# Z gate's w3 products in two row tiles of 64 contraction rows, with a PSUM bank each and a second VectorE addition

**Profile.** The page is one execution under the profiler, slowest core; times in us unless marked ns, Lnnn a source line. Parts: engine busy times, 40 slices in busy tenths (PEclk is TensorE's granted clock), DMA queues, the critical chain, the costliest instruction groups (busy, mean ns, idle before and its releaser), DMA issues.

```text
span 964.9 us, 11929 instructions
## 1 busy us (share of the span) xinstructions
PE 951.7 (99%) x4085; PEld 765.7 (79%) x4085; DVE 705.2 (73%) x1224; ACT 492.1 (51%) x812; POOL 30.5 (3%) x42
## 2 busy tenths in 40 slices
PE   6999999999999999999999999999999999999997
PEld 5888888888888888888888888888888888888886
DVE  6677877678677787767877678766887578866765
ACT  4654456444555456444554455444554455455543
POOL 3000000000000000000000010000000000000000
PEclk9999999999999999999999999999999999999999
DMA  5221342213322233232332323323233222331112
GB/s 218 88 88 44 110 153 87 87 56 116 132 87 87 71 125 109 87 109 74 100 129 72 123 69 102 132 71 107 87 109 130 73 79 87 130 123 52 44 44 87
DMA packets 53378, 93.53 MB, mean 97 GB/s; under 512 B 5866, under 2 KB 38132, under 8 KB 53236
## 3 DMA queue, kind: packets, MB, share of 16 engines
q1 hardware_dynamic: 53344, 93.35, 28.7%
q10 hardware_dynamic: 20, 0.01, 0.0%
HBM read 44.05 MB, written 40.89 MB: 88 GB/s over the span
## 4 chain that ended last, share of the span: by engine, by line
PE 97%; DVE 1%; issue 1%; POOL 0%; ACT 0%; DMA 0%; POOLq 0%; DVEq 0%
PE bank L338 97%; DVE adjT_lo L597 0%; DVE hn_lo L601 0%; PE bank L352 0%; DVE h_last L683 0%; DVE cand L680 0%; DVE stats L606 0%; POOL w_rows L318 0%; DVE hf_lo L601 0%; POOL rstd L314 0%; PE bank L390 0%; DVE h_first L618 0%; DMA x_in<-in_x 0%; ACT cand L577 0%; DVE x_out L673 0%
## 5 line engine op out<-in xcount | busy, mean ns | idle before, releaser
L724 DVE TENSOR_TENSOR rh<-r_buf,hf 128x512 f32<-128x512 f32 x96 | 66.2, 690 | 142.6 <-ACT r_buf L552 141.8
L338 PE MATMUL bank<-adjT_hi,hn_hi 128*128 128x512 f32 x384 | 152.4, 397 | 0.3 <-DVE adjT_lo L597 0.3
L338 PE MATMUL bank<-adjT_lo,hn_hi 128*128 128x512 f32 x384 | 152.1, 396 | 0.0
L338 PE MATMUL bank<-adjT_hi,hn_lo 128*128 128x512 f32 x384 | 152.1, 396 | 0.0
L577 ACT ACTIVATE cand<-bank,gate_bias 128x512 f32<-128x512 f32 x96 | 66.1, 689 | 114.4 <-PE bank L338 114.4
L492 ACT ACTIVATE a_hi<-bank 128x512 fp32r<-128x512 f32 x96 | 57.0, 594 | 118.7 <-PE bank L338 118.7
L597 DVE TENSOR_TENSOR a_lo<-bank,a_hi 128x512 fp32r<-128x512 f32 x96 | 65.7, 685 | 54.8 <-ACT a_hi L492 54.8
L552 ACT ACTIVATE r_buf<-bank,gate_bias 128x512 f32<-128x512 f32 x96 | 66.2, 690 | 72.6 <-PE bank L338 72.6
L492 ACT ACTIVATE u_kept<-bank 128x512 f32<-128x512 f32 x96 | 57.4, 598 | 77.6 <-PE bank L338 77.6
L680 DVE TENSOR_TENSOR cand<-z_buf,cand 128x512 f32<-128x512 f32 x96 | 64.4, 671 | 35.6 <-ACT cand L577 34.1
L338 PEld LDWEIGHTS bank<-adjT_hi,hn_hi 128*128 128x128 f32 x384 | 72.3, 188 | 18.2 <-issue 0.5
(11 more groups left out here) (85 smaller groups left out, 1851.0 us busy)
## 6 DMA issues: line engine op xcount, KB each, us to landing
h_bounce<-h_blocks SPq DMA_DIRECT2D x47, 512.0 KB, 2.6
h_nodes<-h_bounce SPq DMA_DIRECT2D x188, 128.0 KB, 3.0
x_in<-in_x SPq DMA_DIRECT2D x16, 512.0 KB, 4.5
x_out<-x_in SPq DMA_DIRECT2D x16, 512.0 KB, 2.9
f_bounce<-f_blocks SPq DMA_DIRECT2D x15, 512.0 KB, 2.6
f_feats<-f_bounce SPq DMA_DIRECT2D x60, 128.0 KB, 3.1
out<-x_out SPq DMA_DIRECT2D x14, 512.0 KB, 2.8
w_rows<-in_L_gnn_w_w SPq DMA_DIRECT2D x3, 512.0 KB, 8.4
```

The source lines that it names most:

```text
L338: last = pe.matmul(dst[:, :], w, m, start=start and i == 0, stop=stop and i == len(passes) - 1, skip_group_check=onto)
L724: dve.tensor_tensor(rh[:, c, :], r_buf[:, c, :], hf[s][:, c, :], ALU.mult).then_inc(rh_ready, 1)
```

**Starting point.**

- median of 3 runs: 966.39 us (966.38 to 966.45)
- the profiled execution's own time: 966.73 us, span 964.9 us
- TensorE matmul busy: 951.7 us (99%), 4085 instructions
- TensorE weight load busy: 765.7 us (79%), 4085 instructions
- VectorE busy: 705.2 us (73%), 1224 instructions
- ScalarE busy: 492.1 us (51%)
- chain that ended last: TensorE 97%, VectorE 1%, issue 1%
- mean granted TensorE clock: 0.998 of full speed (2.4 GHz)
- one slot, 439.76 to 459.39 us, VectorE's fullest: 19.63 us long: TensorE 19.63, VectorE 16.88, ScalarE 9.85 us busy

**Task.**

```python
h = relu(layernorm(x))                      # x: 16 graphs x 512 nodes x 256 features
for _ in range(3):                          # adj: 512 x 512, same matrix for in and out
    a_in  = einsum('nm,bmd->bnd', adj, h)
    a_out = einsum('nm,bmd->bnd', adj, h)
    av = concatenate([a_in, a_out], -1)
    z  = sigmoid(av @ w3.T + w3_b + h @ u3.T + u3_b)
    r  = sigmoid(av @ w4.T + w4_b + h @ u3.T + u3_b)
    hv = tanh(av @ w5.T + w5_b + (r * h) @ u5.T + u5_b)
    h  = (1.0 - z) * h + z * hv
out = x + h
```

**Patch.** Two half products for each product of the z gate.

Each of the 12 products of a slot's z gate becomes two with 64 contraction rows each, the upper rows at row tile 0 and the lower at row tile 64. The upper halves are summed in `agg_z[c]`, the lower in `turned[c]`, and each has its own weight load. VectorE adds `u_kept` to the one and then the other bank to that sum. All other products stay as they are.

```diff
--- before.py
+++ after.py
@@ -98,7 +98,7 @@
         hn_hi_ready, hn_lo_ready = sem("hn_hi_ready"), sem("hn_lo_ready")
         hf_hi_ready, hf_lo_ready = sem("hf_hi_ready"), sem("hf_lo_ready")
         hf0_hi_ready, hf0_lo_ready = sem("hf0_hi_ready"), sem("hf0_lo_ready")
-        u_copied, a_hi_ready, a_lo_ready = sem("u_copied"), sem("a_hi_ready"), sem("a_lo_ready")
+        z_half, u_copied, a_hi_ready, a_lo_ready = sem("z_half"), sem("u_copied"), sem("a_hi_ready"), sem("a_lo_ready")
         z_summed, r_ready, z_ready = (sem(n) for n in ("z_summed", "r_ready", "z_ready"))
         rh_ready, rh_hi_ready, rh_lo_ready = sem("rh_ready"), sem("rh_hi_ready"), sem("rh_lo_ready")
         keep_ready, cand_ready, zc_ready, h_ready = (sem(n) for n in ("keep_ready", "cand_ready", "zc_ready", "h_ready"))
@@ -353,6 +353,18 @@
                                             src[:, c, m * P:(m + 1) * P], ident[:, :])
                 return last
 
+            def linear_by_rows(name, upper, lower, c, src_hi, src_lo):
+
+                passes = []
+                for i in range(C):
+                    wh, wl = wT_hi[name][:, i, c * P:(c + 1) * P], wT_lo[name][:, i, c * P:(c + 1) * P]
+                    passes += [(wh, src_hi[:, i, :]), (wh, src_lo[:, i, :]), (wl, src_hi[:, i, :])]
+                for n, (w, m) in enumerate(passes):
+                    for r, dst in ((0, upper), (P // 2, lower)):
+                        last = pe.matmul(dst[:, :], w[r:r + P // 2], m[r:r + P // 2], start=n == 0,
+                                         stop=n == len(passes) - 1, tile_position=(r, 0))
+                return last
+
             def turn_first():
                 pe.wait_ge(normed, C)
                 for c in range(C):
@@ -463,7 +475,7 @@
                     pe.wait_ge(prep_hi, EARLY + 1)
                     pe.wait_ge(prep_lo, EARLY + 1)
                 for c in range(C):
-                    linear("w3", agg_z[c], c, a_hi, a_lo).then_inc(z_done, 1)
+                    linear_by_rows("w3", agg_z[c], turned[c], c, a_hi, a_lo).then_inc(z_done, 1)
                 if first:
                     pe.wait_ge(prep_hi, len(PREP))
                     pe.wait_ge(prep_lo, len(PREP))
@@ -727,7 +739,9 @@
                     low(rh_lo[:, c, :], rh[:, c, :], rh_hi[:, c, :]).then_inc(rh_lo_ready, 1)
                 for c in range(C):
                     dve.wait_ge(z_done, unit(p, j, c))
-                    dve.tensor_tensor(z_buf[:, c, :], agg_z[c][:, :], u_kept[:, c, :], ALU.add).then_inc(z_summed, 1)
+                    dve.tensor_tensor(z_buf[:, c, :], agg_z[c][:, :], u_kept[:, c, :], ALU.add).then_inc(z_half, 1)
+                    dve.wait_ge(z_half, unit(p, j, c))
+                    dve.tensor_tensor(z_buf[:, c, :], turned[c][:, :], z_buf[:, c, :], ALU.add).then_inc(z_summed, 1)
                 if 0 < j < UNITS - 1:
                     take_hidden(p, j + 1)
                 if first:
```

**Outcome.** Change in run time: +2.0%.

The changed kernel takes 985.55 us (median of 4 runs, 985.03 to 985.73), against 966.38 us for the kernel before on the same chip: a ratio of 1.0198, 95% interval 1.0185 to 1.0210, which is 19.2 us slower. The profiled execution spans 983.9 us.

A forecast was written before the change was run, and what follows sets the result against it. The prediction took TensorE to bound the kernel where the change acts. With pairs at the old pace and VectorE's additions off the path, 966.4 us plus 15 us for layout changes gave 982 us, range 954 to 1104.

The forecast's parts named there:

- TensorE bounds the stretch: In the z gate, TensorE is busy throughout and sets the time, one product starting every 0.233 us.
- Halves side by side at the old pace: In the z gate, upper and lower half products run together, each pair at a full product's 0.233 us, adding nothing.
- halves that run one after the other: In the z gate, the two halves don't overlap: 576 x 0.233 = +134 us, 1101 us; chance one in six.
- The rival that two weight loads of 0.188 us would queue up to 0.376 us: In the z gate, a pair's weight loads can't overlap and set its pace: +82 us, 1048 us; chance one in ten.
- The cost of a change of layout: Twice in each of 48 slots, the array empties before the next product: 0.16 us each, 96 x 0.16 = 15 us.
- VectorE's additions stay off the path: 96 more additions of some 0.68 us, 1.3 us a slot, delay only waits that TensorE doesn't see.
- The way to a faster kernel: In the z gate, a second tile hides 0.020 us between products, switches free: 11.6 us less, 955 us; chance of faster 0.17.

**Why the prediction was right, and which term was off.**

**Outcome.** The kernel became 19.2 us slower (966.38 to 985.55 us); 982 us with 954 to 1104 had been forecast. The main cause is the change of the array's layout, from full products of 128 contraction rows to two row tiles (the upper and the lower 64 rows as products of their own) and back, twice in each of the 48 slots. Each change costs 0.20 us: the next product starts 0.32 to 0.33 us after the one before it and the one after that 0.34 to 0.35 us later, where two ordinary steps take 0.47 us. With its two changes an ordinary slot takes 20.00 us in place of 19.63, which makes 18 us in 48 slots; a single wait of 1.0 us for VectorE in the second slot is the rest. With full products instead, but the second bank and the second VectorE addition kept, the kernel took 966.85 us. With four changes of layout in a slot in place of two it took 1005.40 us. With row tiles for only one output chunk, which leaves two changes but halves the pairs, it took 985.94 us.

**TensorE bounds the stretch: held.** It was busy 99% of the span before and after, and every one of these differences appeared in full in the time.

**Halves side by side at the old pace: held, and it was the step that mattered most.** The trace of the kernel before could not show it. In the changed kernel the pairs start every 0.23 us, like the full products before. With both halves on one tile (the upper rows taken twice, the lower ones left out) two half products took 0.47 us and the kernel 1118.74 us, so the concurrency is worth 133 us; the forecast of 1101 us for halves that run one after the other priced it at 134 us, without the cost of the layout. The rival that two weight loads of 0.188 us would queue up to 0.376 us is refuted by the same 0.23 us: the two loads of a pair overlap too, and are shown in 0.19 us together. The Trainium skill, TensorEngine Tiling (Array Packing), Key Properties, states that different tiles can execute weight loads and products in parallel; the trace agrees, with 0.23 us for a pair.

**The cost of a change of layout: right mechanism, size too small.** The prediction took the shown duration of a product, 0.394 us, less the ordinary step, 0.233, and got 0.16 us each, 15.4 us in all. Measured are 0.20 us at each change and 18 us over the slots. That is 2.5 us of the 3.8 between the sum and the measured 985.6; 1.0 us more is the wait for VectorE, below. The term was also wrong in its parts. The next product starts before the 0.394 us that the profile gives its forerunner are over, after 0.32 to 0.33, which loses only 0.09 to 0.10. The other 0.11 is a term that the sum didn't have: the new layout's first weight load doesn't run ahead during the last product but starts with its own product, and the follower comes 0.34 us later. The weight-load rows show this as a stop of 0.37 us. The Trainium skill, TensorEngine Tiling (Array Packing), Key Properties, says that changing the tiling mode drains the engine. The trace agrees in that a change costs time, 0.20 us; as the ends of products are modelled in a profile, it doesn't show that the array was empty.

Full products with two waits of TensorE on its own last product in each slot show that the second part is no property of the tiles. They gave the same 0.50 us first product and the same 0.34 us to its follower, with a longer first step of 0.44 to 0.46 us, 0.32 us lost each time and 996.76 us. So a change of layout is cheaper than a wait on the engine's own results, by some 0.12 us. The run with the six upper half products ahead of the six lower ones shows the second part alone: the lower tile's first product, in a layout that was already set, has its weight load at its own start, and its follower comes 0.34 us later. What makes the first step 0.33 us was not resolved.

**VectorE's additions stay off the path: held, but for one wait.** Each of the 96 further additions was put at 0.68 us of time that VectorE has to spare. They took 65 us more of its busy time; the idle time before the next candidate fell from 1.31 to 0.25 us in an ordinary slot. TensorE waited 1.0 us for `a_lo` once, in the second slot of the kernel. With full products and both additions that wait was 0.3 us. The prediction put this at nothing, as it had looked at slots in the middle only, not at the start.

**The way to a faster kernel did not come.** The prediction gave 955 us for the case that a second tile hides the 0.020 us by which the step of 0.233 us exceeds the 0.213 us of 512 columns, one a cycle at 2.4 GHz, and that a change of layout costs nothing (576 x 0.020 is 11.5 us; it has 11.6). The pairs keep the step of the full products, 0.23 us, and each change costs 0.20 us, so neither condition held.

**What to carry to other kernels.**

Splitting a full 128-row contraction in two row tiles gave TensorE nothing here: the pair took the time of the one product, 0.23 us, and a half product without a partner took that time too. Where row tiles are used, for contractions that are short by nature, put all products of one layout together: here each change cost 0.20 us, almost a whole 512-column product, whether 12 pairs, six pairs or three full products stood between two changes. To price a stop of TensorE, read two steps of starts, the one into the stop and the one behind it, since here the first weight load after it was exposed, which made the second step 0.34 us; the duration shown for one product is not the price.

**What the hardware showed beyond this.**

In these traces the two row tiles are streams of their own. With the six upper halves of a chunk issued ahead of its six lower ones, the first lower product, seventh in order, started while the fourth upper one was still to start, and the kernel took 1013.31 us (one run) and not the 1095 to 1120 expected from products that start in order. The Trainium skill, TensorE: Matmul & The Clock Gate, Part 3: Packing small matmuls — row/col tiling, The mechanism, says that products start and end strictly in program order; this trace shows that their starts don't across two row tiles, and here the measurement decides. The ends shown in a trace are modelled, and their order was not measured by a run of its own, so a semaphore on the last product of one tile should not be taken as the end of the other without a trace.
